# A residual FFN with block-scaled quantization: the closing layer norm by tokens through TensorE transposes, and two chunks per quantizing instruction

### What is the reference?

```python
x = L0_attn_hidden_states                       # (4, 2048, 2048) float32
x = layernorm(x + attention(x))                 # linear attention, D = 128
gate = q_act(x) @ q_w(w_gate).T                 # I = 8192, H = 2048
up   = q_act(x) @ q_w(w_up).T
down = q_act(silu(gate) * up) @ q_w(w_down).T
out  = layernorm(x + down)                      # over the 2048 features of a token, eps 1e-5
```

### Which lines change?

The closing norm no longer works on features in partitions. DVE adds a chunk of the product to the residual (`last_add`); PE transposes the sum in 128x128 blocks of f32 against an identity loaded from `cst` (`turn`), into the banks the product came from; ACT copies it back over the residual's place (`last_out`), so tokens lie on partitions. DVE takes the moments of 512 features at a time with `bn_stats` and joins them with `bn_aggr`; mean and deviation are then one number per partition, and DVE and ACT scale half of the features each, into buffers that are stored as rows of `y`, 1 MB per 128 tokens, eight stores. The residual's chunks are loaded with one transfer each, four before the weight tile 185 and the others after one weight tile each. In quantizing, each DVE and ACT instruction covers two chunks. The host puts the features back in order (`COLS`).

```diff
+        xq2 = lambda c: XQ[:, c * T:(c + 2) * T].rearrange("p (c t) -> p c t", c=2)
+        intq2 = lambda c: RAWB[:, c * 2 * T:(c + 2) * 2 * T].rearrange(
+            "p (c t) -> p c t", c=2)[:, :, 0:T]
         hi = lambda ap: ap.bitcast(BF16).rearrange("p (n two) -> p n two", two=2)[:, :, 1]
         SC, INV = SCI[:].bitcast(BF16)[:, 0:T], SCI[:].bitcast(BF16)[:, T:2 * T]
         ABH = [AB[:].bitcast(BF16)[:, j * T:(j + 1) * T] for j in range(2)]
-        F8 = [AB[:].bitcast(FP8)[:, j * T:(j + 1) * T] for j in range(4)]
...
-        def x2(ch, th):
-            if ch < 8:
-                return XQ[:].bitcast(F32)[:, ch * T + th * 512: ch * T + th * 512 + 512]
-            s = 2 * (ch - 8) + th
-            return RAW[:, s * T + 512: s * T + 1024]
+        X2L = XQ[:].bitcast(F32).rearrange("p (c t) -> p c t", c=8)
+        X2H = RAW[:].rearrange("p (c s t) -> p c s t", c=8, s=2)[:, :, :, 512:1024]
+        def x2(ch):
+            return X2L[:, ch, :].rearrange("p (s t) -> p s t", s=2) if ch < 8 else X2H[:, ch - 8]
+        def x2_block(chs, tb):
+            lo, hi_ = chs.start, chs.stop
+            if lo < 8:
+                return X2L[:, lo:hi_, tb * 128:(tb + 1) * 128]
+            return X2H[:, lo - 8:hi_ - 8, tb // 4, tb % 4 * 128:tb % 4 * 128 + 128]
+        ID = ZRP
+        BN = SQT[:, 0:NB * 24].rearrange("p (b n) -> p b n", b=NB)
+        MV = SQT[:, 256:256 + 2 * NB].rearrange("p (b n) -> p b n", b=NB)
+        RSD, NMR = SQT[:, 288:288 + NB], SQT[:, 304:304 + NB]
+        OUT = [W[i][:] for i in range(5)] + [Z[0][:].bitcast(F32), Z[1][:].bitcast(F32), P[:].bitcast(F32)]
...
+                last_down = 2 * ((NG - 1) * PPG + 16)
+                def load_x2(ch):
+                    h.wait_ge(d_acc[ch % 2], 16 * (8 * (NG - 2) + ch // 2 + 1))
+                    h.dma_start(out=x2(ch), in_=acc3[:, ch, :].rearrange("p (s t) -> p s t", s=2)
+                                ).then_inc(d_x2[ch], 16)
                 for n in range(NTILE):
-                    if n == 2 * ((NG - 1) * PPG + 18) + NW:
-                        h.wait_ge(p_t, 2 * ((NG - 1) * PPG + 16))
-                        h.wait_ge(v_y, HC * (NG + 1))
-                        for ch in range(HC):
-                            h.wait_ge(d_acc[ch % 2], 16 * (8 * (NG - 2) + ch // 2 + 1))
-                            for th in range(2):
-                                h.dma_start(out=x2(ch, th), in_=acc3[:, ch, th * 512:(th + 1) * 512]
-                                            ).then_inc(d_x2[ch // 4], 16)
+                    if n == last_down + 4 + NW:
+                        h.wait_ge(p_ND, 2)
+                        h.dma_start(out=ID[:], in_=cst[:, 3 * 128 + 7:]).then_inc(d_id, 16)
+                        h.wait_ge(p_t, last_down)
+                        for ch in range(4):
+                            load_x2(ch)
+                        h.wait_ge(v_y, HC // 2 * (NG + 1))
                     if n < 2:
                         h.wait_ge(a_xpb, NB)
                     elif n < NW:
@@ -195,12 +218,15 @@
                         h.wait_ge(v_n, n - NW + 1)
                     h.dma_start(out=W[n % NW][:], in_=wall[n * 128:(n + 1) * 128, :]
                                 ).then_inc(d_w[n % NW], 16)
-                for ch in range(HC):
-                    for th in range(2):
-                        h.wait_ge(v_out, 4 * ch + 2 * th + 2)
-                        h.dma_start(out=yT3[:, ch, th * 512:(th + 1) * 512], in_=x2(ch, th)
-                                    ).then_inc(d_out, 16)
-                h.wait_ge(d_out, 16 * 2 * HC)
+                    if n >= last_down + 4 + NW:
+                        load_x2(n - last_down - NW)
+                for ch in range(2 * 16 - NW - 16, HC):
+                    load_x2(ch)
+                for tb in range(NB):
+                    h.wait_ge(v_out, tb + 1)
+                    h.wait_ge(a_out, tb + 1)
+                    h.dma_start(out=y[tb * 128:(tb + 1) * 128, :], in_=OUT[tb]).then_inc(d_out, 16)
+                h.wait_ge(d_out, 16 * NB)
...
-                        h.wait_ge(v_x2, 4 * (d_no(kp) - 8 * (NG - 1)) + 2 * t + 2)
+                        h.wait_ge(a_tm, 2 * (d_no(kp) - 8 * (NG - 1)) + t + 1)
...
+                def turn(k):
+                    for t in range(2):
+                        ch = 2 * (k % PPG - 16) + t
+                        h.wait_ge(v_x2, ch + 1)
+                        for tb in range(NB):
+                            o = bank(2 * k + t) * 512 + tb * 128
+                            mm = h.transpose(PS[:, o:o + 128], x2_block(slice(ch, ch + 1), tb)[:, 0, :], ID[:])
+                        mm.then_inc(p_tr, 1)
                 for k in range(0, NPAIR):
                     g, r = k // PPG, k % PPG
+                    last = g == NG - 1 and r >= 18
+                    if last and r == 18:
+                        h.wait_ge(d_id, 16)
+                        turn(k - 2)
                     opens = r == 16 or k == 0
                     if r == 17 or k == 1:
                         continue
@@ -342,24 +382,18 @@
                             free_banks(n)
                         h.wait_ge(v_q, k + 2)
                         for c in range(HC):
-                            h.wait_ge(v_iq, HC * (0 if k == 0 else g + 1) + c + 1)
+                            h.wait_ge(v_iq, HC // 2 * (0 if k == 0 else g + 1) + c // 2 + 1)
                             for n in tiles:
                                 tile_step(n, c, src(c))
                     else:
                         for n in tiles:
+                            if last and n % 2 == 1:
+                                turn(k - 1)
                             free_banks(n)
                             h.wait_ge(v_q, k + 1)
                             for c in range(HC):
                                 tile_step(n, c, src(c))
-                h.wait_ge(v_sum, 2 * (HC - 1))
-                h.wait_ge(v_ss, HC - 1)
-                for th in range(2):
-                    h.matmul(ps(th), ones_sb, YST[0][:, th * 512:(th + 1) * 512],
-                             start=True, stop=True).then_inc(p_sx, 1)
-                for th in range(2):
-                    h.matmul(ps(2 + th), ones_sb, YST[1][:, th * 512:(th + 1) * 512],
-                             start=True, stop=True).then_inc(p_sx, 1)
+                turn(NPAIR - 1)
...
-                    dst = xq if q == 0 else intq
+                    dst = xq2 if q == 0 else intq2
                     n0 = HC * q
+                    both = lambda ap: ap.unsqueeze(1).broadcast_to([128, 2, T])
+                    two = lambda ap: ap.rearrange("p (c t) -> p c t", c=2)
                     h.wait_ge(v_sc, 6 * q + 6)
-                    for c in range(HC + 3):
+                    for c in range(0, HC + 4, 2):
+                        m0 = n0 // 2 + c // 2
                         if c < HC:
                             if c >= 4:
-                                h.wait_ge(a_f8, n0 + c - 3)
-                            h.tensor_tensor(F8[c % 4], raw(c), INV, Alu.mult, saturate=False).then_inc(v_y, 1)
+                                h.wait_ge(a_f8, m0 - 1)
+                            o = AB[:].bitcast(FP8)[:, (c % 4) * T:(c % 4 + 2) * T]
+                            h.tensor_tensor(two(o), two(RAW[:, c * T:(c + 2) * T]), both(INV), Alu.mult,
+                                            saturate=False).then_inc(v_y, 1)
                         if 2 <= c < HC + 2:
                             d = dst(c - 2)
-                            h.wait_ge(a_f8, n0 + c - 1)
+                            h.wait_ge(a_f8, m0)
                             h.tensor_scalar(d, d, 7.5 / 64, -7.5 / 64, Alu.min, Alu.max).then_inc(v_cl, 1)
-                        if c >= 3:
-                            d = dst(c - 3)
-                            h.wait_ge(v_cl, n0 + c - 2)
-                            h.tensor_tensor(d, d, SC, Alu.mult).then_inc(v_iq, 1)
+                        if c >= 4:
+                            d = dst(c - 4)
+                            h.wait_ge(v_cl, m0 - 1)
+                            h.tensor_tensor(d, d, both(SC), Alu.mult).then_inc(v_iq, 1)
...
-                def last_sums(k):
+                def last_add(k):
                     for t in range(2):
                         ch = 2 * (k % PPG - 16) + t
                         b0 = 4 * (k % 2) + 2 * t
                         h.wait_ge(p_t, 2 * k + t + 1)
-                        h.wait_ge(d_x2[ch // 4], 16 * 8)
-                        for th in range(2):
-                            h.tensor_tensor(x2(ch, th), x2(ch, th), ps(b0 + th), Alu.add).then_inc(v_x2, 1)
-                        if ch == 0:
-                            continue
-                        h.wait_ge(v_x2, 2 * ch + 2)
-                        for th in range(2):
-                            sl = slice(th * 512, th * 512 + 512)
-                            if ch > 1:
```

(115 more changed lines are left out.)

### Where does the old version spend its time?

One profiled execution on the slowest core, in us unless ns is written; L12 is line 12 of the kernel. 1 busy time (PEld: TensorE's weight loads), 2 busy tenths in 40 slices (PEclk: granted clock), 3 DMA queues, 4 the chain that ended last, 5 costly groups with the idle time before them and its releaser, 6 DMA issues.

```text
span 2161.0 us, 21249 instructions; the slowest of 8 cores (2123.0 to 2161.0 us)
## 1 busy us (share of the span) xinstructions
PE 1548.6 (72%) x6724; PEld 689.6 (32%) x6724; DVE 1973.5 (91%) x1823; ACT 1205.9 (56%) x946; POOL 41.8 (2%) x52
## 2 busy tenths in 40 slices
PE   5765018888757899888479988875799898555660
PEld 3622003333322343333134433332334333222220
DVE  2347799999999899999999999999999999996988
ACT  2312356666656666666566766665676666643420
POOL 0000000000000000000000000000010000000000
PEclk9767559999978999999699999997999999877885
DMA  8300532344317873333167633331776333324104
GB/s 276 117 0 16 193 121 79 117 138 136 117 39 161 180 203 119 117 128 145 39 159 206 180 128 145 118 117 39 200 194 191 117 117 126 146 73 165 56 1 155
DMA packets 50366, 274.20 MB, mean 127 GB/s; under 512 B 5584, under 2 KB 5712, under 8 KB 24144
## 3 DMA queue, kind: packets, MB, share of 16 engines
q1 hardware_dynamic: 43344, 247.68, 31.9%
q0 software_dynamic: 6912, 25.17, 8.3%
HBM read 230.89 MB, written 41.94 MB: 126 GB/s over the span
## 4 chain that ended last, share of the span: by engine, by line
issue 44%; DVE 35%; PE 9%; DMA 5%; ACT 5%; DVEq 1%; SPq 1%; ACTq 0%
DVE Z L589 6%; DVE N L610 5%; DMA W<-wall 4%; DVE TR L525 4%; DVE RAW L555 3%; PE PS L327 3%; ACT P L776 2%; DVE ESW L540 2%; PE PS L299 2%; DVE N L599 1%; DVE AB L503 1%; PE PS L267 1%; DVE RAW L507 1%; DVE RAW L466 1%; SPq L188 1%
## 5 line engine op out<-in xcount | busy, mean ns | idle before, releaser
L327 PE MATMUL PS<-XQ,N 128*128 128x512 bf16 x4096 | 925.4, 388 | 242.3 <-DVE XQ L511 122.2
L327 PE MATMUL PS<-RAW,N 128*128 128x512 bf16 x2048 | 481.8, 397 | 244.0 <-DVE RAW L511 133.8
L327 PEld LDWEIGHTS PS<-XQ,N 128*128 128x128 bf16 x4096 | 403.9, 100 | 764.1 <-issue 313.8
L726 ACT ACTIVATE Z<-W 128x2048 bf16<-128x2048 bf16 x192 | 366.7, 1911 | 242.8 <-DVE N L599 152.9
L599 DVE TENSOR_TENSOR N<-W,Z 128x2048 int16<-128x2048 f32 x192 | 440.0, 2292 | 0.2 <-DVE Z L589 0.2
L776 ACT ACTIVATE P<-Z,CST 128x4096 uint16<-128x4096 uint16 x96 | 356.0, 3708 | 122.6 <-DVE Z L589 122.5
L327 PEld LDWEIGHTS PS<-RAW,N 128*128 128x128 bf16 x2048 | 204.3, 101 | 521.5 <-issue 311.1
L589 DVE TENSOR_TENSOR Z<-Z,LW 128x4096 bf16<-128x4096 bf16 x96 | 220.3, 2294 | 4.1
L610 DVE TENSOR_TENSOR N<-N,P 128x4096 bf16<-128x4096 int16 x96 | 220.2, 2294 | 0.6 <-issue 0.5
L605 DVE TENSOR_TENSOR P<-P,TW 128x4096 bf16<-128x4096 bf16 x96 | 220.1, 2293 | 0.0
L709 ACT ACTIVATE AB<-RAW 128x1024 bf16<-128x1024 bf16 x75 | 79.3, 1057 | 142.7 <-DVE RAW L555 113.8
(11 more groups left out here) (132 smaller groups left out, 862.6 us busy)
## 6 DMA issues: line engine op xcount, KB each, us to landing
W<-wall SPq DMA_DIRECT2D x192, 1024.0 KB, 5.1
acc<-SCI POOLq DMA_DIRECT2D x24, 512.0 KB, 6.7
acc<-AB POOLq DMA_DIRECT2D x24, 512.0 KB, 10.1
RAW<-xT SPq DMA_DIRECT2D x16, 512.0 KB, 20.1
W<-xP SPq DMA_DIRECT2D x8, 1024.0 KB, 6.3
acc<-RAW SPq DMA_DIRECT2D x16, 512.0 KB, 2.6
XQ<-acc SPq DMA_DIRECT2D x16, 256.0 KB, 7.2
RAW<-acc SPq DMA_DIRECT2D x16, 256.0 KB, 10.7
```

The costliest lines, as they stand in the source:

```text
L327: mm = h.matmul(ps(bank(n) + th), nt(n)[:, c * 128:(c + 1) * 128], rhs[:, th * 512:(th + 1) * 512], start=c == 0, stop=c == HC - 1)
L726: h.activation(Z[k % 2][:, t * 2048:(t + 1) * 2048], hi(W[n % NW][:]), Act.Abs, scale=1.145).then_inc(a_z, 1)
```

### What were the times without the change?

| | before |
|---|---|
| time, median of 3 (range) | 2153.14 us (2152.8 to 2158.26) |
| the profiled execution | 2162.5 us; span of its slowest core 2161.0 us |
| spans of the eight cores | 2123.0 to 2161.0 us |
| PE busy | 1548.6 us (72%) |
| DVE busy | 1973.5 us (91%) |
| ACT busy | 1205.9 us (56%) |
| DMA rate, mean and highest of 40 slices | 127 and 276 GB/s |

### What was expected?

VectorE was taken to set the pace where the change acts, busy 91% of the span; 8 (quantizing) + 21 (pairs) + 13 (wait) + 22 (norm) = 64 us gave 2089 us, range 2066 to 2112.

### Faster or slower?

Run time went down by 3.8%.

The changed kernel takes 2079.16 us (median; 2058.08 to 2106.75) against 2152.97 us; the ratio is 0.962, 95% interval 0.957 to 0.967, so about 82 us (71 to 92) are gone. The two medians lie 74 us apart, because the ratio leaves out the run of 2106.75 us, in which one die ran slow. The run that was profiled took 2087.26 us. First the page of the changed kernel: span, busy time by engine, and the two groups that answer to the earlier trace rows (count, busy us, mean ns).

A forecast was written before the change was run, and what follows sets the result against it.

The forecast's parts named there:

- Quantizing: Five quantizing stages: 240 instructions on 1024 columns become 120 on 2048; half of up to 0.16 us each counted, 8 us.
- The wait behind the residual: VectorE's 15.6 us stand, a weight tile queued behind 8 MB of residual, mostly goes with four chunks loaded ahead: 13 us.
- Pairs of the last down stage: Six 1024-column VectorE passes become two, 4.9 us less a pair; transposes add TensorE work, so 3.5 counted, six pairs, 21 us.
- The closing norm: From first sum matmul to last scaling 64.8 us; after the change 42 us counted, a gain of 22.
- the forecast of 42 us: Closing norm after the change: about 22 us of work, but eight 1 MB stores at 276 GB/s take about 30 us.
- the 64.8 us that it started from: Closing norm before the change, from the first sum matmul to the last scaling.
- The way to slower: Last down stage: transposes cost 0.88 us each, 14 us a pair; TensorE needs 30 us a pair: 2162 us; slower 0.02.

### Why was the prediction right, and which of its terms were off?

The prediction was 2089 us, range 2066 to 2112; 2079.16 us were measured. The main cause of the 82 us is the norm by tokens: that part alone, with the old quantizing and the old load order, made the kernel 59 us faster (ratio 0.972). It works in two places. In the last down stage it takes the sum and square passes off VectorE, so a pair takes 17.34 us instead of 22.69; and in the closing norm 32.7 us pass from the last add to the end, where 67.2 us had passed from the matmul of the sums to the end. Taking only those passes away, with the old norm kept, shortened the last stage and its end by 28 us on most cores. The smaller parts: the new load order alone took away the wait behind the residual's transfers (14 us in the stage, ratio 0.9953); two chunks per instruction alone gave 1.2 us in each of five stages (ratio 0.998, not told apart from 1).

- **Quantizing, 8 us forecast.** The mechanism held: a stage takes 31.98 us instead of 33.16, so 6 us in all. The overlap of neighbouring instructions had been allowed for, slightly too little.
- **The wait behind the residual, 13 us forecast.** Right: 14. VectorE had stood 15.6 us because a weight tile queued behind 8 MB. With the order alone changed, the first pair of the stage shrank from about 35 to 20 us, the later pairs kept 22.7, and the stretch to the end lost 14 us. With the norm by tokens in place the new order is worth 9 us, so the two gains overlap by 5.
- **Pairs of the last down stage, 21 us forecast.** A little too little: 24. Once the wait is gone, the first pair falls from 20.0 to 17.34 us and the next four from 22.69 to 17.35 (one of them 17.69); the sixth runs into the closing norm and is counted there. The step that was mis-sized is the price of the transposes: 4 to 6 us a pair had been estimated from f32 matmuls with a 512-column operand, at the lower clock, with two passes and exposed loads. Sixteen transposes take 2.20 us. TensorE then needs 16.0 us of a pair's 17.35 and waits 1.34 us for VectorE, so all of the 5.35 us a pair that VectorE saves is kept. With every transpose issued twice TensorE fills the pair, and the end comes 5 us later. The forecast had no term for TensorE's clock, and there it had luck: the 64 matmuls of a pair took 15.3 to 16.8 us before and take 13.98 now, on six of the eight cores and from the second or third pair on, and this nearly pays for the transposes. At the old durations TensorE would need about 17.5 to 19 us a pair (an estimate from these rows), more than VectorE.
- **The closing norm, 22 us forecast.** Too little, and the largest miss: 34 us. The forecast said that eight bunched stores of 1 MB would set the end, and they do: with half of every row stored, the stretch from the first store to the end fell from 23 to 24 us to 14 to 18. But their rate had been taken as 276 GB/s, the highest of forty slices of the profile before, and it is 354 GB/s, so that 30 us became 23.7. That slice had not shown what the transfers can do. The other 5 us: the first store starts 9 us after the last add, where the forecast of 42 us left 12 beside the stores, and the 64.8 us that it started from end with the last scaling, 2.4 us before the span does. The Trainium skill, "HBM Reference", section Specifications (TRN2), gives an effective bandwidth of about 358 GB/s per core; by it, 8.39 MB would take 23.4 us as an estimate. The trace of the slowest core agrees, with 354 GB/s over 23.7 us; how far the stores of the eight cores overlapped in time is not shown.
- **Scaling off VectorE.** Before, 64 passes of 512 columns took 44.9 us, since a mean and a deviation that vary along the row are tensors and need a multiplication and a subtraction each. With tokens on partitions they are one number per partition: one instruction does both, 0.81 us per 1024 f32 columns where an add of two tensors takes 1.21, and ScalarE does the other half beside it at 1.23 us. The Trainium skill, "VectorE: DVE Perf Modes", section Walkthrough: the 8-slice pipeline in each mode, says: "This is how fp32 `tensor_scalar` gets 2× while fp32 `tensor_tensor` is stuck at 1×." The 0.81 against 1.21 us here go that way, by a factor of 1.5 per instruction and not 2.
- **The way to slower**, transposes of 0.88 us each, did not come: sixteen in a row take 0.14 us each. Its 2162 us sets 44 us lost in the pairs against 35 of gains and leaves out the 8 us forecast for quantizing.

By the traces, without the two cores that took 170 us, the parts add up to 6 + 14 + 24 + 34 = 78 us, against 64 forecast, 82 by the ratio and 74 between the medians.

### What carries over to other kernels?

A reduction over partitions leaves its statistics as full rows, and every later step pays for them as tensors; when the matrix engine has a gap, transposing the data once makes the statistics per-partition scalars, and here it bought 59 us for 2.2 us of transposes a pair. Price a transpose from a transpose, not from an f32 matmul with 512 columns, and price a bunch of large stores by a stretch in which transfers were the limit, not by the highest slice of a profile in which they weren't. Check also what the second engine's clock does once the first is relieved: here it decided whether TensorE stayed behind VectorE. When bulk loads and tiles share a queue, let only what is needed next go first: spreading the residual over the weight tiles cost nothing in the pairs.

### What did the runs show of the hardware that was not expected?

- At a granted clock of 1.00 (2.4 GHz) 128x128 f32 transposes take 0.14 us each in a train of sixteen (one lasts 0.28 us from start to end, so neighbours overlap), and the second of two with the same operands costs 0.09 us (32 in 3.68 us against 16 in 2.20).
- TensorE's matmuls became faster where its gaps became shorter. In the kernel before, the 64 matmuls of a pair took 15.3 to 16.8 us, mostly behind gaps of 6 to 7 us, at a granted clock of 0.84 to 0.90 in the trains of its slowest core; in the changed kernel six cores take 13.98 us in most pairs, behind transposes and a gap of 1.34 us, at 1.00. With only the sum and square passes left out, a train took 13.97 us behind a gap of 1.39 and 15.66 behind one of 3.51. No run varied the gap by itself. One pair of the kernel before, and one of core 4 of the changed kernel, which comes next:

```profile
2007.54 16.03 PE L327 MATMUL PS<-RAW,N 128*128 128x512 bf16 x64 [7.25 <-DVE XQ L565]
```

```profile
1970.78 16.98 PE L353 MATMUL PS<-RAW,N 128*128 128x512 bf16 x64
```

- The end of the changed kernel depends on TensorE's clock. In the profiled run of the changed kernel cores 4 and 5 had a granted clock near 0.81 through the stage, between the two levels of 1.2 and 2.4 GHz: 64 matmuls took 16.98 us instead of 13.98, with the transposes 19 us a pair, more than VectorE's 17.35. VectorE's first pair took 20 to 21 us, the others stayed 17.3, but TensorE fell behind, and the last adds waited for it:

```profile
2006.84 1.22 DVE L603 TENSOR_TENSOR RAW<-RAW,PS 128x1024 f32<-128x1024 f32 x1 [2.23 <-PE PS L353]
2017.34 1.22 DVE L603 TENSOR_TENSOR RAW<-RAW,PS 128x1024 f32<-128x1024 f32 x1 [9.28 <-PE PS L353]
```

These are from core 4; the first store there is 56 us after the last pair's first VectorE instruction, on the other cores 44. From the start of the stage to the end these two cores took 170 us, the other six 155. In the run with only the load order changed, four cores had a granted clock of 0.74 to 0.76 in the stage and four 0.83 to 0.85, and all took 212.8 to 214.6 us: with pairs of 22.7 us the clock had room. On cores at 0.81, relief of the engine that set the pace has moved the limit next door, from VectorE to TensorE.
